# Turning the distance features with a rounded matrix product in place of the float32 transpose

### What is the reference?

```python
x = layernorm(x + project(expmap0(adj @ logmap0(x))))          # 16 graphs, 512 nodes, 128 channels
h = relu(bn(conv1d(x.T, conv1_w)));  h = bn(conv1d(h, conv2_w, pad=8))     # 17 taps
x_conv = relu(h + x.T).T
s = x @ w_se.T + b_se                                          # 3 numbers per node
sq = sum(s * s, -1)
dist = sq[:, :, None] + sq[:, None, :] - 2 * s @ s.T           # 512 x 512 per graph
A = exp(-dist) * mask
x_nmp = A @ relu(x @ w_msg.T + b_msg)
x = layernorm(x + gru(concat(x_conv, x_nmp), x))
```

### What was edited?

`main_factors` calls a matmul with the `uv` tile as weights and a float32r copy of the identity as the moving operand, 128 columns wide, where it called a transpose of the same bits read as float32 with the float32 identity. The copy of the identity is made once on ScalarE near the start, behind the copy of the first convolution's weights, and TensorE waits for it once.

```diff
+        ident_r = sb("ident_r", [128, 128], F32R)
...
             def conv1_high():
                 act.wait_ge(S["prep_small"], 16)
                 act.activation(c1_hi[:], w_st[:, 0:128], ACT.Copy).then_inc(S["c1_hi_done"], 1)
+                act.wait_ge(S["prep_ident"], 16)
+                act.activation(ident_r[:], ident[:], ACT.Copy).then_inc(S["ident_done"], 1)
...
             def main_factors(b):
                 i = b % 2
                 if b == 0:
                     pe.wait_ge(S["rows_zero"], 5)
+                    pe.wait_ge(S["ident_done"], 1)
                 pe.wait_ge(S["uv_done"], b // 2 + 1)
                 if i and b > 1:
                     pe.wait_ge(S["npre_done"], b - 1)
                 for t in range(T):
-                    last = pe.transpose((bank_y if i else bank_d[0])[0:2 * SIDE, tile(t)], uv[:, i * T + t, :].bitcast(F32),
-                                        ident[:])
+                    last = pe.matmul((bank_y if i else bank_d[0])[0:2 * SIDE, tile(t)], uv[:, i * T + t, :], ident_r[:],
+                                     start=True, stop=True)
                 last.then_inc(S["uv_mm"], 1)
```

More of the change, by code:

```diff
@@ L167, in build @@
             root_done ln_ready ln_done art_done level1_done filt_vec filt_copy filt_cc filt_pc filt_pool conv_hi_done conv_lo_done
-            c1_hi_done c1_lo_done gru_hi_done gru_lo_done
+            c1_hi_done c1_lo_done ident_done gru_hi_done gru_lo_done
             xt_done supp_mm ss_done pow_n norm_done th_done rnorm_done fac_done y1_done st1_done mv1_done ve1_done
```

### Where does the old version spend its time?

One profiled execution on the slowest core, in us unless ns is written; L12 is line 12 of the kernel. 1 busy time (PEld: TensorE's weight loads), 2 busy tenths in 40 slices (PEclk: granted clock), 3 DMA queues, 4 the chain that ended last, 5 costly groups with the idle time before them and its releaser, 6 DMA issues.

```text
span 422.5 us, 7675 instructions
## 1 busy us (share of the span) xinstructions
PE 404.3 (96%) x2576; PEld 354.4 (84%) x2576; DVE 342.1 (81%) x906; ACT 294.9 (70%) x778; POOL 150.6 (36%) x142
## 2 busy tenths in 40 slices
PE   8897999999999999999999999999999999979990
PEld 4684976799889998899889998899989998869870
DVE  5898998598968977788968978788968978689844
ACT  6489967678396757778396756868396856868443
POOL 2676191360415331361315431261305422141213
PEclk9999999999999999999999999999999999999996
DMA  8945030203420152001430152001420000001001
GB/s 303 385 167 174 2 126 6 94 2 63 139 101 0 26 174 101 2 0 40 161 101 0 27 157 100 20 2 38 163 99 2 25 26 1 2 0 51 2 0 50
DMA packets 9445, 30.97 MB, mean 73 GB/s; under 512 B 1088, under 2 KB 1344, under 8 KB 7232
## 3 DMA queue, kind: packets, MB, share of 16 engines
q1 hardware_dynamic: 9408, 30.50, 21.3%
HBM read 26.30 MB, written 4.19 MB: 72 GB/s over the span
## 4 chain that ended last, share of the span: by engine, by line
PE 82%; DVE 8%; ACT 5%; issue 2%; DMA 1%; POOL 1%; SPq 0%; ACTq 0%; DVEq 0%
PE bank_q L1471 13%; PE bank_p L1471 13%; PE bank_s L1382 10%; PE bank_d L1486 3%; PE bank_p L1367 3%; PE bank_p L1368 3%; PE bank_p L1369 3%; PE bank_q L1367 3%; PE bank_q L1369 3%; PE bank_q L1368 3%; PE bank_y L1369 2%; PE bank_y L1368 2%; PE bank_y L1367 2%; PE bank_q L1423 2%; PE bank_d L1369 2%; PE bank_d L1367 2%
## 5 line engine op out<-in xcount | busy, mean ns | idle before, releaser
L321 POOL TENSOR_TENSOR xd<-x1t,nn 128x512 f32<-128x512 f32 x16 | 20.4, 1275 | 88.8 <-ACT nn L634 88.7
L1028 DVE TENSOR_TENSOR e<-e,adj_sb 128x512 f32<-128x512 f32 x64 | 42.4, 682 | 7.7 <-ACT e L575 7.7
L1382 PE MATMUL bank_s<-xt,adj_sb 128*128 128x128 f32 x416 | 48.6, 275 | 0.0
L1382 PEld LDWEIGHTS bank_s<-xt,adj_sb 128*128 128x128 f32 x416 | 47.6, 192 | 0.5 <-issue 0.5
L1033 DVE TENSOR_TENSOR am_lo<-e,am_hi 128x512 fp32r<-128x512 f32 x56 | 37.9, 682 | 10.4 <-ACT am_hi L579 10.4
L575 ACT ACTIVATE e<-bank_d 128x512 f32<-128x512 f32 x64 | 37.4, 586 | 9.8 <-PE bank_d L1486 9.7
L579 ACT ACTIVATE am_hi<-e 128x512 fp32r<-128x512 f32 x56 | 35.1, 631 | 5.4 <-DVE e L1028 5.4
L312 POOL TENSOR_TENSOR cv<-u,x1t 128x512 f32<-128x512 f32 x16 | 20.7, 1317 | 41.8 <-DVE u L1045 41.8
L293 POOL TENSOR_TENSOR norm<-ss,pow_half 128x4 f32<-128x4 f32 x16 | 16.4, 1023 | 47.9 <-ACT squares L507 47.9
L605 ACT ACTIVATE ghn<-bank_d,der 128x512 f32<-128x512 f32 x16 | 10.9, 681 | 30.6 <-PE bank_d L1369 30.6
L1471 PE MATMUL bank_q<-h_hi,conv_hi 128*128 128x260 f32 (+1 forms) x168 | 27.8, 290 | 0.0
(11 more groups left out here) (276 smaller groups left out, 1219.2 us busy)
## 6 DMA issues: line engine op xcount, KB each, us to landing
adj_sb<-in_adj_t SPq DMA_DIRECT2D x16, 1024.0 KB, 5.7
out<-y_out SPq DMA_DIRECT2D x16, 256.0 KB, 6.1
x_rows<-in_x SPq DMA_DIRECT2D x14, 256.0 KB, 3.1
x_ahead<-in_x SPq DMA_DIRECT2D x6, 512.0 KB, 10.8
w_st<-in_w_conv SPq DMA_DIRECT2D x1, 1088.0 KB, 8.1
gru_st<-in_w_gru SPq DMA_DIRECT2D x1, 576.0 KB, 16.2
x_early<-in_x SPq DMA_DIRECT2D x2, 256.0 KB, 5.9
bms<-in_b_ms SPq DMA_DIRECT2D x1, 264.0 KB, 12.4
```

What stands on the lines that cost most here:

```text
L1028: dve.tensor_tensor(e[:, i, t, :], e[:, i, t, :], adj_sb[b % 4][:, t, :], ALU.mult).then_inc(S["am_done"], 1)
L1382: last = pe.matmul(support_bank(n)[:, tile(t)], adj_sb[n % 4][:, j, tile(t)], weighted(n)[:, j, :], start=j == 0, stop=j == T - 1)
```

### How fast was the old version?

| | before |
|---|---|
| time, median of 3 runs | 424.87 us |
| profiled execution, time | 424.44 us |
| its span | 422.5 us |
| PE (TensorE matmul) busy | 404.3 us, 96% |
| PEld (TensorE weight load) busy | 354.4 us, 84% |
| DVE (VectorE) busy | 342.1 us, 81% |
| ACT (ScalarE) busy | 294.9 us, 70% |
| POOL (GpSimd) busy | 150.6 us, 36% |
| mean granted TensorE clock | 0.992 |
| chain that ended last | PE 82%, DVE 8%, ACT 5% |

### What was expected?

TensorE was taken to bound the kernel where the change acts. Saving 43 ns on each of 64 tiles (2.75 us), less a small start cost, gave 424.9 - 2.6, about 422.3 us, range 421.3 to 432.4.

### Faster or slower?

Run time went down by 0.52%.

The changed kernel takes 423.0 us (median of 20 runs, 422.3 to 425.66), the kernel before 425.5 us on the same chips (20 runs, 424.52 to 428.32). The medians are 2.5 us apart. The ratio is 0.9948, 95% interval 0.9936 to 0.9961: 2.2 us faster, 1.7 to 2.7 us by the interval. That is faster, as forecast, and the time is 0.7 us from the forecast number, 422.3 us.

A forecast was written before the change was run, and what follows sets the result against it.

The forecast's parts named there:

- TensorE bounds the kernel there: Middle steps: TensorE never stops, so nearly all of the 16 turns, 7.0 us in sum, lie on the path.
- a narrow rounded product goes at the rate of the wide ones: Products in main_factors: about 0.43 ns a column plus 10 to 12 ns, 67 ns at 128 columns, saving 2.75 us over 64 tiles.
- the weight load of 64 columns hides behind the product: Products in main_factors: a 64-column load, 111 ns as a record, was expected to hide behind a 67 ns spacing.
- The sum: Whole kernel: 424.9 - 2.6, about 422.3 us, from the saving in the turns and the identity copy at the start.
- the copy of the identity costs 0.1 to 0.2 us at the start: Start, on ScalarE: the added copy of the identity can cost 0.1 to 0.2 us.
- The slow case: Products in main_factors: two 112 ns records, 224 ns a tile, 7.3 us more, 432.2 us; slower by over 0.3%: chance 0.28.

### Why was the prediction right, and which term it missed?

The main cause of the 2.2 us is that a rounded product of 128 moved columns passes TensorE in 60 ns where the float32 transpose of the same tile took 110 ns, at a place where TensorE never waits for another engine. In the middle steps a pair of graphs takes 47.51 instead of 47.82 us. Eight pairs at 0.31 us would be 2.5 us; the two ends, where TensorE waits for the features anyway (1.6 us in all), give less, and the profiled executions show 2.0 us between the first turn and that of the last pair. With every product issued twice the period rose by 0.48 us for eight more products, which is 60 ns each by a way that doesn't rest on the modelled ends of records. With the same product made of unrounded float32 operands the period rose to 49.33 us, so leaving out the transpose brings nothing by itself; the operands must be rounded too.

- That TensorE bounds the kernel there and nearly all turns lie on the path: right. TensorE waits for no engine between 80 and 331 us, before or after.
- That a narrow rounded product goes at the rate of the wide ones: right. The straight line through products of 256 and 512 columns gave 67 ns at 128, and 60 were measured (128 cycles of the granted 2.4 GHz are 53 ns). The saving of a turn is 0.20 us instead of the 0.17 us forecast.
- That the weight load of 64 columns hides behind the product: right. With weights of 32 columns the turn took the same 0.24 us. With weights of 128 columns the loads stood 113 ns apart, a turn took 0.40 us, and the period was 47.82 us, so the whole gain was gone. The 111 ns from which this was argued were the record of a load for a transpose; the rounded load of 64 columns has a record of 137 ns and hides all the same. The Trainium skill, "TensorE: Matmul & The Clock Gate", section "LDWEIGHTS (loading the stationary operand)", has a load go by its columns P at about P/1.2 ns; an estimate from that is 107 ns for 128 columns and 53 ns for 64. The 113 ns measured for 128 agree within 6 ns; for 64 these runs show only that the load hides behind 60 ns.
- The term that was missing is what a short turn costs the operation behind it. The sum had the products' own loads in it, and put the step to the next operation at nothing. It measured 0.05 us before the convolution and 0.02 us before the transposes, 0.07 to 0.08 us a pair or about 0.6 us in all. With the two turns put side by side, so that the convolution follows transposes again, the period of three steps fell to 47.45 us; the same order with transposes for turns left it at 47.83. For the 0.05 us the size speaks for the convolution's first weight load, of 128 columns: it starts together with the last short product (both at 185.04 us in one middle step), such loads stand 113 ns apart, and 113 less the 60 ns of the product is 0.05 us. A transpose of 110 ns hides it. This is worked out and not shown by a run with a smaller load at that place. The 0.02 us are something else: they were gone with weights of 32 columns in the turn, although the transposes' load stayed as it was, and their cause is open.
- This miss and the 7 ns by which the product was over-priced largely cancel, which is luck: forecast 8 x 0.043 = 0.34 us a pair, measured 0.31 us. Most of the 0.7 us between the forecast time and the measured one is the start of the sum: it went out from 424.9 us, and the kernel before took 425.5 us in the 20 runs.
- That the copy of the identity costs 0.1 to 0.2 us at the start: wrong, it costs nothing that shows. From a product group ahead of the copy to the first turn it is 26.22 us before and 26.24 us after; ScalarE's 0.32 us lie in slack.
- The slow case, 432.2 us, and with it the upper end of the range, rested on the narrow product being handled like a plain float32 one. It is not. That case was also under-priced: with the products made in plain float32 one run took 435.75 us and the period was 49.33 us, 1.51 us over the kernel before and not 0.92 us, since each change between these products and their neighbours adds 0.14 to 0.20 us to the two records of 109 ns.

### What carries over to other kernels?

Where TensorE is full, a small product is priced by two spacings, its moved columns and the load of its weights, and the larger counts: here 60 ns with up to 64 weight columns, 113 ns with 128. When a product gets shorter, price also the step to the operation behind it, whose load may have been hiding behind the old length. Short products next to each other pay this step once: here that was worth 0.05 us a pair. Where one execution's span is moved by its start and by the clock, the period of a repeated step reads a difference of hundredths of a microsecond that the total can't.

### What did the runs show of the hardware?

- A float32r product of 128 moved columns took 60 ns with weights of 32 or 64 columns, half of the 121 ns for 256 columns. The Trainium skill, "TensorE: Matmul & The Clock Gate", section "Back-to-back issue gap", gives a sustained spacing of about 81 ns for N = 128; here it was 60 ns, and the measurement decides.
- Plain float32 products with 64 weight columns stood apart from their neighbours by a gap of 0.17 us in the loads at every change, though transposes and rounded products of the same 64 columns did not. The Trainium skill, "TensorEngine Tiling (Array Packing)", section "Key Properties", says that changing the tiling mode drains TensorE. Whether that is at work here is open: the gap came with one kind of 64-column product and not with the two others.
- TensorE's granted clock fell from 2.4 to 1.2 GHz for 3.4 us near the end of one profiled execution, some 2 us behind a wait of 1.26 us, and not in the execution of the kernel before with a wait of 1.27 us at the same place.
